# A recurrence stage: key and receptance products placed between decay, head-sum and mix products

**Profile.** The page is one execution under the profiler, slowest core; times in us unless marked ns, Lnnn a source line. Parts: engine busy times, 40 slices in busy tenths (PEclk is TensorE's granted clock), DMA queues, the critical chain, the costliest instruction groups (busy, mean ns, idle before and its releaser), DMA issues. The chain is left out here.

```text
span 3283.9 us, 58105 instructions
## 1 busy us (share of the span) xinstructions
PE 2982.5 (91%) x24902; PEld 1831.8 (56%) x24902; DVE 1140.1 (35%) x2344; ACT 831.2 (25%) x1640; POOL 472.4 (14%) x719
## 2 busy tenths in 40 slices
PE   8977999999989999999976989999969999998498
PEld 4433455555545476676754666666635555554456
DVE  3450122222222111010104566565531454545542
ACT  2212344444430011111112222222212222221130
POOL 0000000000013211111113233233320000000100
PEclk9998999999989999999996888888879999998799
DMA  2010111110013455565632000000020010100521
GB/s 82 1 39 35 42 62 52 52 36 19 26 42 101 153 187 177 183 194 172 200 101 101 2 2 2 2 2 2 2 84 19 22 36 24 36 27 9 208 108 57
DMA packets 58307, 221.87 MB, mean 68 GB/s; under 512 B 8848, under 2 KB 9969, under 8 KB 45253
## 3 DMA queue, kind: packets, MB, share of 16 engines
q1 hardware_dynamic: 45892, 193.93, 16.6%
q0 software_dynamic: 12160, 24.25, 3.9%
HBM read 170.64 MB, written 47.51 MB: 66 GB/s over the span
## 5 line engine op out<-in xcount | busy, mean ns | idle before, releaser
L880 PE MATMUL PS<-moe_rowsT,moe_wg 128*128 128x256 f32 x800 | 182.6, 381 | 28.1 <-issue 28.1
L1084 DVE TENSOR_TENSOR moe_hid<-PS,moe_sg 128x512 f32<-128x512 f32 x50 | 34.6, 691 | 491.1 <-ACT moe_sg L933 491.1
L567 ACT ACTIVATE ca_E<-PS 128x800 f32<-128x800 f32 (+1 forms) x192 | 159.7, 832 | 132.2 <-PE PS L471 130.2
L458 PE MATMUL PS<-ca_wv,ca_ctx 128*128 128x512 f32 (+1 forms) x384 | 188.6, 615 | 0.1
L880 PEld LDWEIGHTS PS<-moe_rowsT,moe_wg 128*128 128x128 f32 x800 | 150.0, 190 | 62.6 <-issue 44.4
L880 PE MATMUL PS<-moe_rowsT,moe_w 128*128 128x256 f32 x800 | 180.8, 379 | 0.0
L1862 PE MATMUL PS<-ma_wv,ma_ctx 128*128 128x512 f32 (+1 forms) x384 | 176.9, 604 | 0.8 <-DVE ma_V L1972 0.8
L892 PE MATMUL PS<-moe_w,moe_hid 128*128 128x512 f32 x400 | 175.8, 592 | 1.5 <-issue 1.5
L439 PE MATMUL PS<-ca_ctx,ca_wk 128*128 128x361 f32 x512 | 172.0, 479 | 2.4 <-DVE ca_QT L595 2.4
L1942 ACT ACTIVATE ma_E<-PS,ma_shift,ma_scale 128x800 f32<-128x800 f32 (+1 forms) x96 | 97.8, 1019 | 269.9 <-PE PS L1884 267.9
L1852 PE MATMUL PS<-ma_ctx,ma_wk 128*128 128x361 f32 x512 | 164.0, 473 | 0.7 <-ACT ma_QT L1929 0.7
(11 more groups left out here) (422 smaller groups left out, 5038.8 us busy)
## 6 DMA issues: line engine op xcount, KB each, us to landing
moe_w<-in_moe_W SPq DMA_DIRECT2D x52, 1024.0 KB, 7.2
moe_wg<-in_moe_Wg SPq DMA_DIRECT2D x26, 1024.0 KB, 4.9
slots<-ca_zero SPq DMA_DIRECT2D x10, 1320.0 KB
moe_rows<-slots SPq DMA_DIRECT2D x25, 528.0 KB, 8.1
ca_ctx<-in_ctxT SPq DMA_DIRECT2D x16, 722.0 KB
ma_ctx<-in_ctxT SPq DMA_DIRECT2D x16, 722.0 KB
homes<-X SPq DMA_DIRECT2D x32, 200.0 KB
rb_w_a<-in_L_ffn_wq SPq DMA_DIRECT2D x1, 4096.0 KB
```

The lines of the kernel that those rows point to most:

```text
L458: mm = eng.matmul(PS[0:n, proj_bank(b, 8 + m), :], ctx[:, b % 2, c, at:at + n], wv[:, c, :], start=c == 0, stop=c == C - 1)
L567: eng.activation(E[0:n, o % 2, u % 3, :, :], PS[0:n, 4:8, 0:2 * T], ACT.Exp, scale=HEAD_X ** -0.5).then_inc(s_e, 1)
L880: mm = eng.matmul(PS[:, k, o * ROWS:(o + 1) * ROWS], w[:, par, c, h * P:(h + 1) * P], rowsT[:, i % 2, c, :], start=c == 0, stop=c == C - 1)
```

**Timings so far.**

| What | Value |
| --- | --- |
| median of three runs | 3281.77 us |
| profiled execution, its own time | 3285.71 us |
| its span | 3283.9 us |
| mean granted TensorE clock | 0.933 |
| busy: TensorE, VectorE, ScalarE, GpSimd | 2982.5, 1140.1, 831.2, 472.4 us |
| stretch 2050 to 2150 us: busy TensorE, VectorE, ScalarE | 92.59, 58.91, 26.36 us |
| clock granted in that stretch | 0.85 |

**Computes.**

```python
xx = shifted - hidden
z = tanh((hidden + xx * time_maa_x) @ time_maa_w1).reshape(Bq, Tq, 5, DMIX)      # DMIX = 32
mw, mk, mv, mr, mg = einsum('btfd,fdc->fbtc', z, time_maa_w2)
xw, xk, xv, xr, xg = (hidden + xx * (time_maa_n + mn) for n in "wkvrg")
r, k, v, g = xr @ W_r.T, xk @ W_k.T, xv @ W_v.T, silu(xg @ W_g.T)
w = exp(-exp(tanh(xw @ time_decay_w1) @ time_decay_w2 + time_decay))
# for each head of 64, over the tokens:
#   out_t = r_t (u * k_t v_t + S);  S = k_t v_t + w_t * S
out = (out - mean) * rsqrt(var + EPS) * ln_gamma + ln_beta    # per head
x = layernorm(x + (out * g) @ W_o.T)
```

**Patch.** The results of a pair get new numbers in the ring, and TensorE's order follows them. In the even iteration the k mixes now come ahead of the decay input product, and the order behind the transposes becomes K0, D2_0, D2_1, K1, head sums, D2_2, D2_3, K2, two r mixes, K3, two r mixes, R0, R1. Before it was D1, the k mixes, all D2, the r mixes, transposes, head sums, K0 to K3, R0, R1. In the odd iteration R3 moves from behind the second fine block to behind the fourth. ScalarE's order follows, and its squares move behind the receptances. VectorE's and GpSimd's orders stay; no product is added or removed.

```diff
-MIX_AT = {"w": 1, "k": 6, "r": 14, "v": 26, "g": 31}
-Z_AT, D1_AT, D2_AT, K_AT, R_AT, V_AT, G_AT = 0, 5, 10, 18, 22, (30, 35), 36
-BY_ACT = (0, 5, *range(10, 14), *range(18, 26), 30, *range(35, 40))
+Z_AT, D1_AT = 0, 9
+MIX_AT = {"w": (1, 2, 3, 4), "k": (5, 6, 7, 8), "r": (17, 18, 20, 21), "v": (25, 26, 27, 28), "g": (31, 32, 33, 34)}
+K_AT, D2_AT, R_AT, V_AT, G_AT = (10, 13, 16, 19), (11, 12, 14, 15), (22, 23, 24, 29), (30, 35), (36, 37, 38, 39)
+BY_ACT = (Z_AT, *sorted((D1_AT, *K_AT, *D2_AT, *R_AT, *V_AT, *G_AT)))
...
@@ TensorE @@
                 if heads:
                     fine(b, 1)
-                if ahead and not even:
-                    feature_rows(n, "r", R_AT, 3)
                 if behind:
                     project(b - 1)
...
                 if heads:
                     fine(b, 3)
+                if ahead and not even:
+                    feature_rows(n, "r", R_AT, 3)
+                if heads:
                     far(b)
                 if ahead:
                     if even:
+                        mixes(n, "k")
                         decay_in(n)
-                        mixes(n, "k")
-                        for i in range(C):
-                            decay_out(n, i)
-                        mixes(n, "r")
                     else:
                         values(n, 0)
                         mixes(n, "g")
                 if behind:
                     new_transposes(b - 1)
+                if ahead and even:
+                    feature_rows(n, "k", K_AT, 0)
+                    decay_out(n, 0)
+                    decay_out(n, 1)
+                    feature_rows(n, "k", K_AT, 1)
                 if heads:
                     head_sums(b)
                 if ahead:
                     if even:
-                        for i in range(C):
-                            feature_rows(n, "k", K_AT, i)
+                        decay_out(n, 2)
+                        decay_out(n, 3)
+                        feature_rows(n, "k", K_AT, 2)
+                        mixes(n, "r", (0, 1))
+                        feature_rows(n, "k", K_AT, 3)
+                        mixes(n, "r", (2, 3))
                         feature_rows(n, "r", R_AT, 0)
                         feature_rows(n, "r", R_AT, 1)
@@ ScalarE, even iteration @@
                     if ahead:
-                        decays(n)
+                        keys(n, 0)
+                        decays(n, (0, 1))
                     if behind:
                         save_xT(b - 1)
                     if ahead:
-                        keys(n, 0)
-                    if heads:
-                        square(b)
-                    if ahead:
-                        for i in range(1, C):
-                            keys(n, i)
+                        keys(n, 1)
+                        decays(n, (2, 3))
+                        keys(n, 2)
+                        keys(n, 3)
                         receptances(n, 0)
                         receptances(n, 1)
                     if heads:
+                        square(b)
                         affine_oT(b)
```

More of the change, by code:

```diff
@@ L1257, in z_rows, with mixes @@
                 mm.then_inc(s_pr, 1)
-            def mixes(n, name):
+            def mixes(n, name, of=range(C)):
                 f = MIXES.index(name)
@@ L1264, in mixes @@
                     eng.wait_ge(s_act, len(BY_ACT) * n + 1)
-                for c in range(C):
-                    r = MIX_AT[name] + c
+                for c in of:
+                    r = MIX_AT[name][c]
                     bank_free(n, r)
@@ L1278, in decay_out @@
                 if i == 0:
-                    eng.wait_ge(s_act, len(BY_ACT) * n + 2)
-                bank_free(n, D2_AT + i)
-                eng.matmul(PS[:, bank(D2_AT + i), 0:SPAN], dec_w2[:, i * P:(i + 1) * P], tw[:, :], start=True, stop=True).then_inc(s_pr, 1)
+                    eng.wait_ge(s_act, len(BY_ACT) * n + BY_ACT.index(D1_AT) + 1)
+                bank_free(n, D2_AT[i])
+                eng.matmul(PS[:, bank(D2_AT[i]), 0:SPAN], dec_w2[:, i * P:(i + 1) * P], tw[:, :], start=True, stop=True).then_inc(s_pr, 1)
             def feature_rows(n, name, at, i):
@@ L1287, in feature_rows @@
                         eng.wait_ge(s_wt[name], 16)
-                bank_free(n, at + i)
+                bank_free(n, at[i])
                 for c in range(C):
-                    mm = eng.matmul(PS[:, bank(at + i), 0:SPAN], wt[name][:, c, i * P:(i + 1) * P], xfs[name][:, c, :], start=c == 0, stop=c == C - 1)
+                    mm = eng.matmul(PS[:, bank(at[i]), 0:SPAN], wt[name][:, c, i * P:(i + 1) * P], xfs[name][:, c, :], start=c == 0, stop=c == C - 1)
                 mm.then_inc(s_pr, 1)
@@ L1439, in decay_tanh, with decays @@
                 eng.activation(tw[:, :], result(n, D1_AT)[0:HEAD_R, 0:SPAN], ACT.Tanh).then_inc(s_act, 1)
-            def decays(n):
-                for i in range(C):
-                    eng.activation(ew[:, i % 2, :], result(n, D2_AT + i)[:, 0:SPAN], ACT.Exp, bias=cols[:, 6, i:i + 1])
+            def decays(n, of):
+                for i in of:
+                    eng.activation(ew[:, i % 2, :], result(n, D2_AT[i])[:, 0:SPAN], ACT.Exp, bias=cols[:, 6, i:i + 1])
                     eng.drain()
@@ L1447, in keys @@
             def keys(n, i):
-                ps = by_batch(result(n, K_AT + i))
+                ps = by_batch(result(n, K_AT[i]))
                 eng.activation(K[:, n % 2, i, :, 0:T], ps, ACT.Copy)
@@ L1452, in receptances @@
             def receptances(n, i):
-                eng.activation(R[:, n % 2, i, :, 0:T], by_batch(result(n, R_AT + i)), ACT.Copy).then_inc(s_act, 1)
+                eng.activation(R[:, n % 2, i, :, 0:T], by_batch(result(n, R_AT[i])), ACT.Copy).then_inc(s_act, 1)
             def values(n, i):
@@ L1458, in gates @@
             def gates(n, i):
-                ps = result(n, G_AT + i)[:, 0:SPAN]
+                ps = result(n, G_AT[i])[:, 0:SPAN]
                 eng.activation(half_g[:, i, :], ps, ACT.Copy, scale=0.5)
@@ L1597, in right_levels @@
                 if 0 in levels:
-                    eng.wait_ge(s_act, len(BY_ACT) * (b // NB) + BY_ACT.index(R_AT + 3) + 1)
+                    eng.wait_ge(s_act, len(BY_ACT) * (b // NB) + BY_ACT.index(R_AT[3]) + 1)
                     if b >= 1:
@@ L1715, in left_levels @@
                 if 0 in levels:
-                    eng.wait_ge(s_act, len(BY_ACT) * (b // NB) + BY_ACT.index(K_AT + 3) + 1)
+                    eng.wait_ge(s_act, len(BY_ACT) * (b // NB) + BY_ACT.index(K_AT[3]) + 1)
                     if b >= 1:
```

**Predicted.** TensorE is busy over most of the stage, but each even half holds a serial VectorE chain that loses its cover. Seven pairs add 28 to 70 us, likeliest about 38: 3320 us, range 3295 to 3358 us.

**After the run.** The edit cost 1.8% of the run time.

The changed kernel takes 3340.06 us (median of four runs, 3335.91 to 3356.77), the kernel before 3282.38 us (3278.2 to 3284.56): 58 us more, a ratio of 1.018 with a 95% interval of 1.016 to 1.02. The profiled execution's span went from 3283.9 to 3334.1 us, and the last out-transposes of the stage begin 48.8 us later (2422.6 before, 2471.4 after), so the loss lies in this stage.

The account below looks back on a forecast made before the run.

Parts of the forecast that it names:

- The cover is lost and TensorE waits ahead of the transposes: Even half: only two receptance products, 2.87 us, stay behind the last receptance mix, so TensorE waits about 8 us.
- The chain itself keeps its length: Even half, VectorE: 11.2 us from receptance input to scaled heads before, with its program order not touched.
- The receptance input comes about 5 us later: Even half: keys, head sums, transposes and ring waits delay the input, less clock gains; net about 5 us.
- the 5 us that a better clock was to give back: Decay and mixes of the even half, before near half clock: about 5 us returned if the clock stays up.
- The keys, counted at full clock as 5.7 us: The 32 key matmuls now ahead of the receptance input add 5.7 us at the undisturbed clock.
- The third term: Head sums, transposes and waits of the two-bank ring ahead of the receptance input: 4 to 5 us.
- The pair grows by 4 to 10 us, likeliest 5.4: Each of seven pairs grows about 4 us at full clock, about 10 us if it falls; likeliest about 38 us in all.
- about 1.1 us of slack: Even half: 1.1 us of slack is used up before the later receptance input lengthens the pair.
- the case in which the clock falls as before: Granted clock falls as it did before, near half in decay and mixes: each pair grows by about 10 us.
- The way to a faster kernel: Clock stays up all pair, odd half starts its chain sooner: 2 us less a pair, 3268 us; faster 0.12.

**Why the prediction was right in its direction and cause, and short in its size.**

The main cause of the slowdown is the place of the four r mixes. The change moved them behind the key products. VectorE takes them, in its fixed order, ahead of a chain of about 11 us (levels of the next batch, centring, squares, variance, power, scaling) that ends in the operand of TensorE's next transposes. Before, four key and two receptance products ran during the chain; after, only the two receptance products do, and TensorE waits 6.6 us in each of the seven even halves, where it waited for nothing before. With the levels, the centring and the squares put ahead of the r mixes and nothing else altered, the kernel took 3287.37 us, 1.0002 of the kernel before, against 1.018 for the change.

- **The cover is lost and TensorE waits ahead of the transposes: right.** The prediction gave about 8 us a pair. The waits for the scaled heads rose from 17.2 to 63.5 us over the stage, 6.6 us for each of seven pairs. TensorE was busy for 4.2 us of the chain on average, and not for the 2.87 us I had used, as the receptance products ran in part at the lower clock; so less of the chain was left to wait for.
- **The chain itself keeps its length: right.** It was 10.9 us before and 10.8 us after, on average.
- **The receptance input comes about 5 us later: the step that failed.** It came 9.2 us later (27.7 us behind the pair's first product, z, before, and 36.9 after). The term that was mis-sized is the 5 us that a better clock was to give back on the decay products and the mixes. The mean granted clock did rise, from 0.76 to 0.85 over these stretches, but these small products hardly gained: the mixes took 7.7 us a half before and 7.9 after, the decay input product 2.9 and 2.9, and only the decay products fell, from 3.0 to 2.2 us, so some 0.8 us came back. The keys, counted at full clock as 5.7 us, took 7.3, as part of them ran at the lower clock: in the even half of batch 4 three of the four took 2.69 to 2.95 us and the other 1.62. The third term, 4 to 5 us for head sums, transposes and ring waits, was if anything too large: idle time rose by 2.8 us a half, and the head sums added some 0.5 us, as the transposes and a part of the head sums already ran before the input was complete in the kernel before. Of the 2.8 us, 1.6 are not the ring but the two receptance products standing directly behind the last mixes and waiting for VectorE to complete their input, a wait that the prediction did not have.
- **The pair grows by 4 to 10 us, likeliest 5.4: low.** It grew by 8.1 us, the 9.2 us less about 1.1 us of slack. That is near the case in which the clock falls as before, 10 us, and the likeliest value leaned to the other, in which it stays up. Seven pairs make 56.5 us; the forecast was 38 us, and 3320 us where 3340.06 was measured, inside the range of 3295 to 3358. That 56.5 us lie so near the measured difference of 58 us is partly luck: the two profiled executions are 50.2 us apart, because the stretch ahead of the seven pairs, most of it the first pair, which has no heads to wait for, was 9.9 us shorter than before. The prediction had no term for that.
- **The way to a faster kernel, an odd half that starts its chain sooner and a clock that stays up: it did not come.** The odd half was 39.6 us before and 39.9 after, at a granted clock of 0.935 and 0.927. One receptance product moved within it without a visible gain. Only in the first pair, where there is nothing to wait for, did the clock stay up: from 1756.6 to 1810 us it was 0.94 in the changed kernel and 0.82 to 0.86 in the three others that interleave, against 0.69 before and 0.72 with the r mixes moved in the old order.

What the interleaving did bring is real, but small beside this. In the even halves TensorE was busy for 257.9 us, 7.6 us less than before, for the same products. With the r mixes moved behind the keys in the old, not interleaved order, the kernel took 3366.73 us, 82.4 us over the kernel before it was timed with, where the change is 57.7 us over it: about 25 us more. The two differ in the place of the k mixes and of one receptance product too, so the 25 us are those of the whole order. With the chain put ahead of the r mixes the new order was still no faster than the old one: up to the r input TensorE was idle for 27.5 us, against 10.1 us before, and 11.5 us of the 27.5 are the receptance products waiting for their input.

What is not settled: how much the ring alone costs, as no run here had more banks (idle time up to the r input rose by 19.4 us with the change, and 8.2 us of that, 1.2 a pair, are left when the waits for that input are taken off); why the clock was lower, and with it the receptance input 1.7 us later, when only the levels were moved; and what the chain put ahead would do to the kernel before. Its even halves held no wait for the scaled heads, so little should be gained there, but it was not run.

**What to carry to other kernels.**

Before moving a small product behind large ones, see who takes its result and what stands behind that take in the taker's program order: here four mixes of about 0.6 us each held back a chain of 11 us that did not need them. Count the work that is left between the moved item and the next place where the chain's end is needed; the wait is the chain less that work (here 10.8 less 4.2 us), and the time lost is how much later the chain starts, less the slack that there was (9.2 less 1.1 us). And when a filler is moved for the clock's sake, let the work of other engines that it covered move with it: the same TensorE order cost 58 us with VectorE's order kept, and nothing with VectorE's chain and ScalarE's squares moved along.

**What the runs showed of the hardware.**

VectorE's instructions with two SBUF inputs took about twice as long while GpSimd worked on its own levels. In the run with the levels ahead of the r mixes, VectorE's timeline:

```profile
2010.47 0.77 DVE L1619 TENSOR_TENSOR rec_XL<-rec_R,rec_Pre 128x200 f32<-128x200 f32 x1
2011.16 0.50 DVE L1620 TENSOR_TENSOR rec_tot<-rec_Pre,rec_W 128x100 f32<-128x100 f32 x1
2011.74 0.62 DVE L1622 TENSOR_TENSOR rec_Pre<-rec_Pre,rec_tot 128x200 f32<-128x200 f32 x1
2012.43 0.65 DVE L1619 TENSOR_TENSOR rec_XL<-rec_R,rec_Pre 128x192 f32<-128x192 f32 x1
```

and in the changed kernel, where GpSimd is idle at that time:

```profile
2022.92 0.37 DVE L1619 TENSOR_TENSOR rec_XL<-rec_R,rec_Pre 128x200 f32<-128x200 f32 x1
2023.20 0.33 DVE L1620 TENSOR_TENSOR rec_tot<-rec_Pre,rec_W 128x100 f32<-128x100 f32 x1
2023.61 0.37 DVE L1622 TENSOR_TENSOR rec_Pre<-rec_Pre,rec_tot 128x200 f32<-128x200 f32 x1
2024.05 0.36 DVE L1619 TENSOR_TENSOR rec_XL<-rec_R,rec_Pre 128x192 f32<-128x192 f32 x1
```

Levels 0 to 4 took 7.1 us there (2010.01 to 2017.06) and 4.4 us here (2022.51 to 2026.94). The Trainium skill, GPSIMD Engine Reference, section Specifications, lists GpSimd's SBUF interfaces as shared with VectorE, with contention for instructions with two SBUF inputs; the trace agrees, with 0.77 us beside GpSimd against 0.37 us alone. It cost nothing directly in that run: behind the levels VectorE still sat idle for 5.49 us until the first r mix.

TensorE's clock fell behind the new wait. The windows of the changed kernel, with busy time and instructions of each engine, and then the clock:

```profile
2025.00:2030.00 5.00, 2.05 (x9) 1.74 (x8) 3.96 (x14) 1.30 (x3) 0.00 (x0) 0.84 0.00 0
2030.00:2035.00 5.00, 1.56 (x73) 1.33 (x73) 1.54 (x4) 0.60 (x2) 1.65 (x1) 0.50 0.00 2
2035.00:2040.00 5.00, 5.00 (x157) 4.27 (x143) 0.91 (x2) 1.15 (x4) 0.00 (x0) 0.53 0.01 3
2040.00:2045.00 5.00, 5.00 (x108) 2.55 (x106) 3.62 (x6) 1.13 (x4) 0.00 (x0) 1.00 0.02 3
```

TensorE was busy for 2.05 and 1.56 us of two stretches of 5 us, and the clock was at the lower level, 1.2 GHz, from there well into the next, fully busy one, where an odd-half receptance product took 3.03 us for the 1.62 us of the same product at full clock. The Trainium skill, TensorE: Matmul & The Clock Gate, section What's actually happening, says that the gate is set by how busy the engine has been recently; the rows agree. So a wait costs its own length and some of the work behind it. Here the second part stayed small: the odd halves behind the waits grew by 0.3 us each.
